# Four buffers instead of two for the sums and target rows of an edge tile, and the scatter one tile later in the queue

## Chip, cores and metric

One core of one Trainium2 chip. The metric is device time in microseconds (us) for one execution of the whole kernel; each kernel is run several times and the median is given.

## What is computed

A graph layer over 50,000 nodes and 50,000 edges, features of 160 floats (64 scalars and 32 vectors of 3). Cut to what matters:

```python
h = relu(layernorm(x))                                  # [50000, 160]
xj = h[dst]                                             # a gather by edge
m0 = s @ Wm_ss * dist + (v . r) @ Wm_vv + s @ Lm_s      # message, scalar part
m1 = (s @ Wm_sv) x r + (v @ Wm_vs) * dist + v @ Lm_v    # message, vector part
agg = segment_sum(concat(m0, m1), src, 50000)           # a scatter-add by edge
out = x + h + update(h, agg)                            # products of node and sum
```

`src` and `dst` were sorted together by `dst`, so neighbouring edges read neighbouring rows of `x`, and write rows of `agg` that lie anywhere.

## The kernel before

It is written engine by engine with semaphores, in two parts that follow each other: `edges`, with 100 tiles of 500 edges (125 partitions x 4), and `nodes`, with 100 tiles of 500 nodes, which starts when every scatter has landed. The change touches `edges` alone, which ends about 1810 us into the span.

One edge tile n goes through these steps; each engine runs its own written-out order of them, one "body" per tile, and works on several tiles at different stages in a body. There are 8 bodies written out, then a hardware loop of 4 bodies a round (`Fori`, so that buffer numbers are constants), then the end.

- **SyncE** (SP) loads `dst_i` (L310, 3 tiles ahead), `xn` (L315, 500 rows of x for the node table, 312.5 KB; waits for the `hn` of ScalarE two tiles back), `src_i`, `row_i` and `at` (L332 to L334), and stores the node table from `ht` (L322, L325).
- **GpSimd** (POOL) issues the indirect DMAs: four gathers a tile, `xg<-x,dst_i` (L379), and four scatters that add into the table, `agg<-total,to_i` (L394). They are interleaved two by two. Before the first of the four scatters of a tile it waits for `total_ready`, `index_ready` and `added`: all scatters of the tile ahead must have landed, since two adds to one row may not overlap. At the start it also fills `agg` with zeros (L142), and the first scatter waits for that.
- **VectorE** (DVE) takes the layernorm statistics of `xn` and of the gathered `xg` (L435, L438), finishes the messages `msg` (L508 to L524), makes the table of equal sources `same` (L461), and in `index` (L488 `rank`, L491, L496 `to_i`) the target rows: the first edge of each source in a tile carries the tile's sum, the others go to a spare row.
- **ScalarE** (ACT) does the relus (`hg`, L573 and L574; `hn`, L583), copies products out of PSUM, and in `sum_out` copies the tile's sums from PSUM: `total<-acc` (L613).
- **TensorE** (PE) transposes (L656, L664), makes the products (L679 to L682) and sums messages with equal source: `acc<-msg,same` (L693).

`total` and `to_i` have two buffers, u = tile mod 2. So `sum_out` of tile n waits until the scatters of tile n-2 have landed (`added`, (n-1) x 64), and the write of `to_i` does as well. GpSimd's body n issues gathers of tile n+2 and scatters of tile n-3:

```python
for half in range(2):
    gather(n + 2, (v + 2) % NX, half)
    scatter(n - 3, 1 - u, half)
```

The bodies of VectorE and ScalarE handle `index(n - 3)` and `sum_out(n - 3)` after `scales(n)`, which needs the gather of tile n.

Of the kernel before, what the change touches and what calls it, by code (L numbers as in the profile page):

```python
# [14 lines left out]
R = 125  # L15
# [177 lines left out]
def edges(nc, ctx, N, ET, x, x_t, src_col, src_row, dst_col, attr_t, consts, agg, hs, hv, hp, ident, edge_w,  # L193
# [8 lines left out]
    def sb(name, shape, dt=F32):  # L202
        return ctx.enter_context(nc.sbuf_tensor(name, shape, dt))
# [35 lines left out]
    to_f = sb("to_f", [R, SUB])  # L239
    to_i = [sb(f"to_i{u}", [R, SUB], I32) for u in range(2)]  # L240
    total = [sb(f"total{u}", [R, SUB, D + SUB]) for u in range(2)]

# [43 lines left out]
    def under2(n):  # L286
        return isinstance(n, int) and n < 2
# [79 lines left out]
    def _(pool):  # L367
# [14 lines left out]

        def scatter(n, u, half):

            if half == 0:
                pool.wait_ge(total_ready, n + 1)
                pool.wait_ge(index_ready, n + 1)
                if is0(n):
                    table_clear(pool)
                else:  # L390
                    pool.wait_ge(added, n * 16 * SUB)
            started()
            for a in (2 * half, 2 * half + 1):
                pool.indirect_dma_start(agg, bass.IndirectOffsetOnAxis(ap=to_i[u][:, a:a + 1], axis=0),  # L394
                                        total[u][:, a, 0:D], None, compute_op=ALU.add)\
                    .then_inc(added, 16)
# [5 lines left out]
        def body(n, v):  # L402
            u = v % 2
            if isinstance(n, int) and n < 2:
                clear_some(pool, n * pieces // 2, (n + 1) * pieces // 2)
            for half in range(2):
                if not (isinstance(n, int) and n + 2 >= ET):
                    gather(n + 2, (v + 2) % NX, half)
                if not (isinstance(n, int) and n < 3):
                    scatter(n - 3, 1 - u, half)  # L410

        for n in range(2 * NX):
            body(n, n % NX)
        with pool.Fori(2, ET // NX - 1) as i:
            for v in range(NX):
                body(i * NX + v, v)
        for n in range(ET - NX, ET + 3):
            body(n, n % NX)
# [3 lines left out]
    def _(dve):  # L422
# [57 lines left out]

        def index(n, u):


            dve.wait_ge(total_ready, n + 1)
            dve.wait_ge(key_step, n * 5 + 5)
            flat = total[u][:, :, :].rearrange("p a f -> p (a f)")
            counts = flat[:, D:D + (D + SUB + 1) * (SUB - 1) + 1:D + SUB + 1]
            nc.vector.tensor_tensor(rank[:, :], own[u][:, :], counts,  # L488
                                    ALU.add).then_inc(index_step, 1)
            dve.wait_ge(index_step, n * 2 + 1)  # L490
            nc.vector.scalar_tensor_tensor(out=to_f[:, :], in0=rank[:, :], scalar=1.0, in1=to_spare[u][:, :],  # L491
                                           op0=ALU.min, op1=ALU.mult).then_inc(index_step, 1)
            dve.wait_ge(index_step, n * 2 + 2)
            if not under2(n):
                dve.wait_ge(added, (n - 1) * 16 * SUB)
            nc.vector.tensor_tensor(to_i[u][:, :], to_f[:, :], col_f[u][:, :], ALU.add).then_inc(index_ready, 1)  # L496

# [37 lines left out]
        def body(n, v):  # L535
# [8 lines left out]
            if runs(n - 3):  # L544
                index(n - 3, 1 - u)
            if runs(n):
# [12 lines left out]
    def _(act):  # L559
# [48 lines left out]

        def sum_out(n, u):
            act.wait_ge(summed, n + 1)  # L610
            if not under2(n):
                act.wait_ge(added, (n - 1) * 16 * SUB)
            nc.scalar.activation(total[u][:, :, :], acc[0:R, :, 0:D + SUB], ACT.Copy).then_inc(total_ready, 1)  # L613

# [10 lines left out]
        def body(n, v):  # L625
# [5 lines left out]
            if runs(n - 3):  # L631
                sum_out(n - 3, 1 - u)
            if runs(n - 1):
# [687 lines left out]
```

## Time and profile before

| | |
|---|---|
| median of 3 runs | 6918.07 us (6914.68 to 6924.16) |
| the profiled execution | 6927.71 us, span 6925.9 us |
| granted TensorE clock, mean | 0.972 |
| edge part | the first 1810 us or so of the span |
| busy in the span | PE 6455.0, DVE 6024.1, ACT 1661.8, POOL 5686.3 us |

In the rows below, PE is TensorE, PEld its weight loads, DVE VectorE, ACT ScalarE, POOL GpSimd, SP SyncE (SPq: its DMA issues). A group of instructions is named by its line in the kernel, its output and its inputs. The time of an indirect DMA on POOL is the time in which GpSimd makes its descriptors, not the transfer. "Idle" is the time before an instruction in which its engine did nothing, with what ended it; "issue" means that the profile shows nothing that it waited for.

### The profile page before, as it was taken

To read this page: it belongs to the slowest core of one execution; us is meant where nothing else is said; L and a number is where in the kernel's file an instruction comes from. 1 tells how busy PE (TensorE), PEld (TensorE's weight loads), DVE (VectorE), ACT (ScalarE), POOL (GpSimd) and SP (SyncE) were. 2 spreads that over 40 slices of the span, in tenths; PEclk is the share of its full clock that TensorE was granted. 3 is DMA by queue.
4 is the path that set the end of the run, shared out by engine and by line. 5 is a ranking of instruction groups with operands and counts; after the bars stand their busy time and mean duration, and the time that the engine had idled before them with its cause. 6 is when DMAs were issued, how large, how long until landed. Compare 5 with 4: busy or idle time off the path is not lost.

```text
span 6925.9 us, 129413 instructions
## 1 busy us (share of the span) xinstructions
PE 6455.0 (93%) x42600; PEld 3418.5 (49%) x42600; DVE 6024.1 (87%) x9732; ACT 1661.8 (24%) x3606; POOL 5686.3 (82%) x2830
## 2 busy tenths in 40 slices
PE   3888888888699999999999999999999999999999
PEld 3888888888433433334343343433334343343433
DVE  4777777777499999999999999999999999999998
ACT  3555555555111111111111111111111111111111
POOL 3777777777588888888888888888888888888888
PEclk7999999989799999999999999999999999999999
DMA  7555555555443433434344343433434344343442
GB/s 263 110 110 110 109 110 111 109 108 109 84 107 85 102 93 90 104 83 105 89 96 98 84 108 86 100 94 89 105 83 105 89 94 100 83 107 87 99 95 58
DMA packets 461032, 701.23 MB, mean 101 GB/s; under 512 B 203468, under 2 KB 386108, under 8 KB 444748
## 3 DMA queue, kind: packets, MB, share of 16 engines
q1 hardware_dynamic: 258876, 602.06, 36.5%
q0 software_dynamic: 202000, 97.69, 8.5%
q14 instruction: 132, 1.08, 0.0%
q8 instruction: 24, 0.39, 0.0%
HBM read 542.16 MB, written 156.12 MB: 101 GB/s over the span
## 4 chain that ended last, share of the span: by engine, by line
PE 65%; DVE 6%; issue 2%; DMA 0%; DVEq 0%; POOL 0%; SPq 0%; POOLq 0%
PE U L1122 22%; PE U L1138 19%; PE ring L1095 10%; PE ring L1058 6%; DVE P L1022 5%; PE prep L1172 2%; PE prep L1075 2%; PE ring L1057 2%; PE prep L1058 1%; PE prep L1173 1%; PE U L1127 1%; PE prep L1057 0%; DMA s_a<-h_scalars 0%; DVE VP L1022 0%; PE U L1160 0%
## 5 line engine op out<-in xcount | busy, mean ns | idle before, releaser
L920 POOL TENSOR_TENSOR G<-s_a,s_b 128x1000 f32<-128x1000 f32 x1000 | 2334.6, 2349 | 364.5 <-PE U L1138 347.8
L1122 PE MATMUL U<-P,sum_w 128*32 128x500 f32 x9600 | 1645.7, 589 | 106.4 <-DVE P L1022 106.4
L1022 DVE TENSOR_TENSOR VP<-ring,v_a 128x1000 f32<-128x1000 f32 x1200 | 1389.2, 1192 | 264.2 <-PE ring L1058 183.6
L1022 DVE TENSOR_TENSOR P<-ring,v_b 128x1500 f32<-128x1500 f32 x800 | 1368.7, 1711 | 143.0 <-PE ring L1095 142.8
L1022 DVE TENSOR_TENSOR P<-ring,v_a 128x1500 f32<-128x1500 f32 x800 | 1366.2, 1708 | 7.0 <-PE ring L1095 7.0
L1160 PE MATMUL U<-VP,w_vv 128*32 128x500 f32 x2400 | 1220.8, 590 | 0.0
L1138 PE MATMUL U<-G,w_ss 128*32 128x500 f32 x8000 | 1094.8, 588 | 7.2 <-POOL G L920 7.2
L394 POOL DMA_INDIRECT agg<-total,to_i x400 | 817.3, 2043 | 277.8 <-DMA agg<-total,to_i 137.3
L930 POOL TENSOR_TENSOR VP<-VP 128x1000 f32<-128x1000 f32 x400 | 941.2, 2353 | 31.4
L927 POOL TENSOR_TENSOR VP<-VP 128x1000 f32<-128x1000 f32 x400 | 937.0, 2343 | 22.6 <-DVE VP L1022 22.5
L693 PE MATMUL acc<-msg,same 125*125 125x164 f32 x3200 | 784.4, 400 | 1.1 <-ACT total L613 1.1
L693 PEld LDWEIGHTS acc<-msg,same 125*125 125x125 f32 x3200 | 752.9, 324 | 1.3 <-issue 1.3
L1122 PEld LDWEIGHTS U<-P,sum_w 128*32 128x32 f32 x9600 | 308.1, 109 | 865.5 <-issue 441.2
L1022 DVE TENSOR_TENSOR P<-ring,s_a 128x2000 f32<-128x2000 f32 (+1 forms) x400 | 683.7, 1709 | 0.0
L973 ACT ACTIVATE s_b<-prep 128x500 f32<-128x500 f32 x300 | 176.4, 588 | 2041.1 <-PE prep L1057 2041.1
L379 POOL DMA_INDIRECT xg<-x,dst_i x400 | 509.3, 1273 | 191.0 <-issue 124.3
L1138 PE MATMUL U<-P,w_ss 128*32 128x500 f32 x4800 | 581.0, 586 | 0.0
L1095 PE MATMUL ring<-parts,w_vs 128*128 128x500 f32 x1600 | 544.8, 421 | 0.0
L679 PE MATMUL lin<-edge_w,turned 128*125 128x256 f32 x800 | 294.2, 453 | 259.5 <-DVE msg L508 259.4
L1095 PE MATMUL ring<-h_parts,w_sv 128*128 128x500 f32 x1600 | 511.5, 401 | 0.0
L1138 PEld LDWEIGHTS U<-G,w_ss 128*32 128x32 f32 x8000 | 231.3, 109 | 494.1 <-issue 484.9
L1095 PEld LDWEIGHTS ring<-parts,w_vs 128*128 128x128 f32 x1600 | 261.6, 188 | 431.8 <-issue 327.9
(98 smaller groups left out, 8010.3 us busy)
## 6 DMA issues: line engine op xcount, KB each, us to landing
s_a<-h_scalars SPq DMA_DIRECT2D x200, 1000.0 KB, 16.0
v_a<-h_vectors SPq DMA_DIRECT2D x400, 375.0 KB, 6.6
agg<-zeros POOLq DMA_DIRECT2D x25, 1262.5 KB, 40.9
xn<-x SPq DMA_DIRECT2D x100, 312.5 KB
A<-agg SPq DMA_DIRECT2D x100, 312.5 KB
X<-x SPq DMA_DIRECT2D x100, 312.5 KB
out<-O SPq DMA_DIRECT2D x100, 312.5 KB
h_parts<-h_high_low SPq DMA_DIRECT2D x100, 250.0 KB, 8.0
```

The source lines that it names most:

```text
L379: pool.indirect_dma_start(xg[v][:, a, :], None, x, bass.IndirectOffsetOnAxis(ap=dst_i[v][:, a:a + 1], axis=0))\
L394: pool.indirect_dma_start(agg, bass.IndirectOffsetOnAxis(ap=to_i[u][:, a:a + 1], axis=0), total[u][:, a, 0:D], None, compute_op=ALU.add)\
L693: ins = nc.tensor.matmul(acc[0:R, a, 0:D + SUB], same[u][:, b, a:T:SUB], msg[u][:, b, :], start=(b == 0), stop=(b == SUB - 1))
L920: nc.gpsimd.tensor_tensor(G[g % 2][:, :, :], s_a[u][:, j0:j0 + JG, :], s_b[:, k - KS_G, :].unsqueeze(1).broadcast_to((128, JG, T)), ALU.mu ...
L927: nc.gpsimd.tensor_tensor(vp[:, 0, :, :], vp[:, 0, :, :], vp[:, 1, :, :], ALU.add)\
L930: nc.gpsimd.tensor_tensor(vp[:, 0, :, :], vp[:, 0, :, :], vp[:, 2, :, :], ALU.add)\
L1022: nc.vector.tensor_tensor(out, ring[n % NR][:, 0:T].unsqueeze(1).broadcast_to((128, out.shape[1], T)), b, ALU.mult).then_inc(made, 1)
L1058: return nc.tensor.matmul(to, sel[c % 2], parts[u][:, 1 + c // 2, :], start=True, stop=True)
L1095: ins = nc.tensor.matmul(to, w[:, half, 128 * k:128 * k + 128], frm, start=(half == 0), stop=(half == 1))
L1122: return nc.tensor.matmul(to, w, moving, start=start, stop=(at == stops[g] and end))
L1138: ins = nc.tensor.matmul(to, w[:, V * half:V * half + V], p[:, m, :], start=False, stop=(at == stops[m % 2] and m >= size - 2))
L1160: return nc.tensor.matmul(to, w[:, V * half:V * half + V], moving, start=(n == first_ride and not half), stop=(n == last_ride))
```

## The change

`total` and `to_i` get four buffers each, v = tile mod 4 (NX is 4). The two waits that guard their reuse move with that: `sum_out` of tile n and the write of `to_i` now wait for the scatters of tile n-4. And GpSimd scatters tile n-4 in its body n, not tile n-3, so that its queue ends one body later. Transfers, arithmetic and the wait between the scatters of one tile and the next stay as they are.

```diff
-    to_i = [sb(f"to_i{u}", [R, SUB], I32) for u in range(2)]
-    total = [sb(f"total{u}", [R, SUB, D + SUB]) for u in range(2)]
+    to_i = [sb(f"to_i{v}", [R, SUB], I32) for v in range(NX)]
+    total = [sb(f"total{v}", [R, SUB, D + SUB]) for v in range(NX)]
...
         def body(n, v):
-            u = v % 2
...
-                if not (isinstance(n, int) and n < 3):
-                    scatter(n - 3, 1 - u, half)
+                if not (isinstance(n, int) and n < NX):
+                    scatter(n - NX, v, half)
...
-        for n in range(ET - NX, ET + 3):
+        for n in range(ET - NX, ET + NX):
             body(n, n % NX)
...
-            if not under2(n):
-                dve.wait_ge(added, (n - 1) * 16 * SUB)
-            nc.vector.tensor_tensor(to_i[u][:, :], to_f[:, :], col_f[u][:, :], ALU.add).then_inc(index_ready, 1)
+            if not (isinstance(n, int) and n < NX):
+                dve.wait_ge(added, (n - NX + 1) * 16 * SUB)
+            nc.vector.tensor_tensor(to_i[v][:, :], to_f[:, :], col_f[u][:, :], ALU.add).then_inc(index_ready, 1)
...
-        def sum_out(n, u):
+        def sum_out(n, v):
             act.wait_ge(summed, n + 1)
-            if not under2(n):
-                act.wait_ge(added, (n - 1) * 16 * SUB)
-            nc.scalar.activation(total[u][:, :, :], acc[0:R, :, 0:D + SUB], ACT.Copy).then_inc(total_ready, 1)
+            if not (isinstance(n, int) and n < NX):
+                act.wait_ge(added, (n - NX + 1) * 16 * SUB)
+            nc.scalar.activation(total[v][:, :, :], acc[0:R, :, 0:D + SUB], ACT.Copy).then_inc(total_ready, 1)
```

GpSimd's queue at its start: the last gathers before the first scatter of all (the one that waits for `table_zero`). The name xg holds for all four buffers, and dst_in1 and dst_in2 are the loads of the indices of tiles 5 and 6.

```order
 L379 DMA xg<-x,dst_i 125x160 x3
 L379 DMA xg<-x,dst_i 125x160 [waits dst_in1,h_ready]
+L379 DMA xg<-x,dst_i 125x160 x3
+L379 DMA xg<-x,dst_i 125x160 [waits dst_in2,h_ready]
 L379 DMA xg<-x,dst_i 125x160
 L394 DMA agg<-total,to_i 50500x160 [waits table_zero,total_ready,index_ready]
```

The second half of tile 5's gathers and the first half of tile 6's now stand ahead of the first scatter.

GpSimd's queue at its end: the last gathers stand above these rows, and below them come the scatters of tiles that have no gather between them any more, four in a row each.

```order
 L379 DMA xg<-x,dst_i 125x160 x2
 L394 DMA agg<-total,to_i 50500x160 x2
+L394 DMA agg<-total,to_i 50500x160 [waits added,total_ready,index_ready]
+L394 DMA agg<-total,to_i 50500x160 x3
 L394 DMA agg<-total,to_i 50500x160 [waits added,total_ready,index_ready]
 L394 DMA agg<-total,to_i 50500x160 x3
```

One more tile than before is scattered with nothing between its scatters.

## Rows read from the trace of the kernel before

**Rows 1.** The page: span, and busy time of each engine.

```profile
span 6925.9 us, 129413 instructions
PE 6455.0 (93%) x42600; PEld 3418.5 (49%) x42600; DVE 6024.1 (87%) x9732; ACT 1661.8 (24%) x3606; POOL 5686.3 (82%) x2830
```

**Rows 2.** Busy time by stretch: window, length, then each engine, PEclk, DMA share, GB/s.

```profile
1000.00:1700.00 700.00, 617.35 (x3327) 588.11 (x3327) 539.16 (x2655) 395.13 (x960) 550.51 (x332) 0.93 0.57 109
```

**Rows 3.** Groups of POOL, 300 to 1700 us: shapes, count | busy us, mean ns | idle before.

```profile
L394 POOL DMA_INDIRECT agg<-total,to_i x332 | 678.0, 2042 | 197.1 <-DMA agg<-total,to_i 116.9 <-issue 80.1
L379 POOL DMA_INDIRECT xg<-x,dst_i x333 | 424.3, 1274 | 101.4 <-issue 101.4
```

**Rows 4.** Waits, 300 to 1700 us: who for whom, us in total, times, longest us.

```profile
ACT total L613 <- DMA agg<-total,to_i: 186.5, 66, 4.5
...
DVE stats L438 <- DMA xg<-x,dst_i: 162.9, 75, 5.2
...
DVE msg L515 <- issue: 67.3, 21, 4.4
...
DVE rank L488 <- ACT total L613: 33.3, 37, 2.1
```

**Rows 5.** POOL's queue in order of time, one tile of the loop: start, us, instruction, [idle before].

```profile
1011.74 2.00 POOL L394 DMA_INDIRECT agg<-total,to_i  x1 [0.30 <-issue]
...
1015.62 1.24 POOL L379 DMA_INDIRECT xg<-x,dst_i  x1 [0.30 <-issue]
1017.89 2.02 POOL L394 DMA_INDIRECT agg<-total,to_i  x1 [1.03 <-DMA agg<-total,to_i]
```

**Rows 6.** The start, in order of time, all engines, up to the first scatter.

```profile
114.18 1.21 POOL L379 DMA_INDIRECT xg<-x,dst_i  x1 [66.68 <-DMA dst_i<-dst]
...
127.95 1.74 ACT L583 ACTIVATE hn<-xn,shift,rstd 125x160 f32<-125x160 f32 x4
...
128.82 0.48 SPq L310 DMA_DIRECT2D dst_i<-dst  x1
...
137.54 0.16 DVE L496 TENSOR_TENSOR to_i<-to_f,col_f 125x4 int32<-125x4 f32 x1
...
138.69 2.08 POOL L394 DMA_INDIRECT agg<-total,to_i  x1 [21.78 <-DVE to_i L496]
```

**Rows 7.** The end of the edge part, in order of time, POOL and ACT.

```profile
1736.36 2.00 POOL L394 DMA_INDIRECT agg<-total,to_i  x1 [0.30 <-issue]
...
1742.73 1.98 POOL L394 DMA_INDIRECT agg<-total,to_i  x1 [4.37 <-DMA agg<-total,to_i]
...
1782.74 0.72 ACT L613 ACTIVATE total<-acc 125x656 f32<-125x656 f32 x1 [12.42 <-DMA agg<-total,to_i]
...
1797.09 1.98 POOL L394 DMA_INDIRECT agg<-total,to_i  x1 [4.44 <-DMA agg<-total,to_i]
```

**Rows 8.** SP in order of time: the load of xn in the tile of rows 5.

```profile
1008.87 0.29 SPq L315 DMA_DIRECT2D xn<-x  x1
```

**Rows 9.** A tile with a late load of xn, in order of time, all engines.

```profile
912.68 1.00 DVE L438 BATCH_NORM_STATS2 stats<-xg 125x6 f32<-125x160 f32 x4 [4.95 <-DMA xg<-x,dst_i]
...
918.72 1.22 PE L679 MATMUL lin<-edge_w,turned 128*125 128x256 f32 x2 [4.57 <-DVE msg L508]
...
927.06 2.00 POOL L394 DMA_INDIRECT agg<-total,to_i  x1 [0.30 <-issue]
...
928.47 0.29 SPq L315 DMA_DIRECT2D xn<-x  x1
...
934.89 2.02 POOL L394 DMA_INDIRECT agg<-total,to_i  x1 [2.72 <-DMA agg<-total,to_i]
```

**Rows 10.** Busy time in two stretches: that tile's products, and the same products after rows 5.

```profile
918.60:923.20 4.60, 4.48 (x16) 4.11 (x17) 4.20 (x13) 1.87 (x4) 3.69 (x4) 0.50 0.56 93
...
1018.70:1021.00 2.30, 2.30 (x19) 2.19 (x17) 1.28 (x7) 1.57 (x4) 2.00 (x2) 1.00 0.32 42
```

**Rows 11.** DMA issues by size: the load of xn.

```profile
xn<-x SPq DMA_DIRECT2D x100, 312.5 KB
```

More of the change, by code:

```diff
@@ L381, in gather, with scatter @@
                     .then_inc(gathered[v], 16)
-        def scatter(n, u, half):
+        def scatter(n, v, half):
             if half == 0:
@@ L393, in scatter @@
             for a in (2 * half, 2 * half + 1):
-                pool.indirect_dma_start(agg, bass.IndirectOffsetOnAxis(ap=to_i[u][:, a:a + 1], axis=0),
-                                        total[u][:, a, 0:D], None, compute_op=ALU.add)\
+                pool.indirect_dma_start(agg, bass.IndirectOffsetOnAxis(ap=to_i[v][:, a:a + 1], axis=0),
+                                        total[v][:, a, 0:D], None, compute_op=ALU.add)\
                     .then_inc(added, 16)
@@ L479, in count, with index @@
                 .then_inc(key_step, 1)
-        def index(n, u):
+        def index(n, v):
+            u = v % 2
             dve.wait_ge(total_ready, n + 1)
             dve.wait_ge(key_step, n * 5 + 5)
-            flat = total[u][:, :, :].rearrange("p a f -> p (a f)")
+            flat = total[v][:, :, :].rearrange("p a f -> p (a f)")
             counts = flat[:, D:D + (D + SUB + 1) * (SUB - 1) + 1:D + SUB + 1]
@@ L544, in body @@
             if runs(n - 3):
-                index(n - 3, 1 - u)
+                index(n - 3, (v + 1) % NX)
             if runs(n):
@@ L631, in body @@
             if runs(n - 3):
-                sum_out(n - 3, 1 - u)
+                sum_out(n - 3, (v + 1) % NX)
             if runs(n - 1):
```

## The prediction, made before any run of the changed kernel

> **What bounds the kernel now.** I read the page first. TensorE is busy for 93% of the span and GpSimd for 82% [rows 1], but these are averages over two parts with different limits, and the change lies in the edge part alone. So I read a stretch from the middle of that part next [rows 2]: of 700 us TensorE is busy for 617, GpSimd for 551 and VectorE for 539, and the granted clock is 0.93. No engine looks full, so the busy shares do not name the bound.
>
> The groups of GpSimd do [rows 3]. From 300 to 1700 us it makes 332 scatters, which are 83 tiles in 1400 us, or 16.87 us a tile. Its busy time is (678.0 + 424.3) / 83 = 13.28 us a tile and its idle time (197.1 + 101.4) / 83 = 3.60 us, together the whole 16.87. All of this idle time is of two kinds: "issue", which stands before each indirect DMA, mostly as 0.30 us, and a wait for `agg<-total,to_i`, which is GpSimd's own earlier scatter: 116.9 us, or 1.41 us a tile. No row there has GpSimd waiting for `total`, `to_i`, an index load or a relu. So in the loop GpSimd waits for nobody but itself, and its queue sets the period.
>
> The queue in order of time shows what that wait is [rows 5]. The last scatter of a tile ends at 1011.74 + 2.00 = 1013.74, two gathers follow, and the first scatter of the next tile starts at 1017.89, 4.15 us after that end. The transfer must land first, and the two gathers cover 2 x 1.56 = 3.12 us of it; 1.03 is left as a wait.
>
> The other engines have slack. VectorE works for 539.16 / 700 x 16.87 = 13.0 us of a tile, and in the stretch it waits 162.9 us (1.96 a tile) for gathered rows [rows 4]. ScalarE waits 186.5 us, 2.25 a tile, before `total<-acc`, for scatters to land [rows 4]. That is the wait that the added buffers remove, and it is the largest on that list.
>
> **The change, part by part.** *The buffers.* ScalarE's wait of 2.25 us a tile goes, since the scatter of four tiles back landed a tile ago or more even though scatters now run a tile later. What was behind it on ScalarE is `row_f`, `col_f`, `ht`, the relus, and through `total` VectorE's `rank`. But `rank` waits for `total` only 33.3 us in all, 0.40 a tile [rows 4]; the rest of ScalarE's wait was hidden under VectorE's messages. So 0.40 us a tile is what reaches VectorE, and it ends in a longer wait for the next gather, whose time GpSimd sets. Value on the path: nothing, and its cover is GpSimd's period of 16.87 against VectorE's 13.0 us of work. If that cover were gone, VectorE's 0.40 a tile would count as it stands.
>
> *The scatter one tile later, in the loop.* A tile still has four gathers and four scatters in the same alternation, with the same wait on the tile ahead. No instruction is added that takes time. What GpSimd waits for (its own landing) is the same. Nothing.
>
> *The start.* The first scatter starts at 138.69, right behind `to_i` of tile 0, written at 137.54 [rows 6]. Now three pairs of gathers stand ahead of it where one stood since 114.18: the second half of tile 5 and the first half of tile 6, four indirect DMAs more at 1.27 + 0.30, some 6.3 us. Tile 5's can run from 117 on. Tile 6's need its index load, issued at 128.82, and the relu of tile 2, done when the `hn` that begins at 127.95 does. If the load lands within 4 us, they are through by 136, ahead of 138.69. So the first scatter starts when it did. The bounds are 0 and +3 us (tile 6's pair on the path); I take 0, as `to_i` is the later by 1 to 3 us.
>
> *The end.* From the first scatter on, GpSimd's queue is the path up to the end of the edge part. In it one tile's gathers less stand between scatters (they ran at the start), and one tile more is scattered alone. Between the scatters at 1742.73 and 1797.09 lie four tiles alone: 54.36 / 4 = 13.59 us each [rows 7]. An interleaved tile takes 16.87 [rows 3]. Gain 3.3 us. It is less than the gathers' 6.3 us since half of them lay under the landing: alone, the scatter waits 4.37 [rows 7] in place of 1.03. The last tile's sums do not gate this: their copy had waited 12.42 us for its buffer [rows 7]. The bounds are -6.3 (gathers at their full time) and 0.
>
> The Trainium skill ("DMA: Bandwidth & Descriptors", section "Anatomy of one DMA — SWDGE (gpsimd) path") gives such a DMA about 2.0 us of fixed time plus its bytes. By that rule the landing would lie wholly under the two gathers, a tile alone would take some 2 us less than 13.59, and the gain at the end would be about 5 us, an estimate from that page. The trace disagrees: 4.15 and 4.37 us, so I go by the rows.
>
> *What the shift does to the landing.* This is the one open price. The wait on the landing is 1.03 us in the tile of rows 5, but 2.72 at 934.89 [rows 9]. What differs is the load of `xn`, 312.5 KB [rows 11]: it is issued at 1008.87, that is 4.87 us before the last scatter's descriptors are done [rows 5, 8], and in the other tile at 928.47, only 0.59 us before their end at 929.06 [rows 9]. Late loads fall on the landing scatter. The slope is (2.72 - 1.03) / (4.87 - 0.59) = 0.39 us per us. `xn` is loaded once ScalarE has done a relu that follows VectorE's index step. If the 0.40 us of `rank` moves it earlier by as much, the wait shrinks by 0.16 us a tile, and over the 94 tiles that stay interleaved by 15 us. Against it: where VectorE had waited 4.95 us for gathered rows, TensorE stood idle for 4.57, its clock fell to 0.50 (1.2 GHz) and its products took twice as long, 4.6 us in place of 2.3 [rows 9, 10], and so that load was late. Longer waits for gathers make that more frequent. I take a third of the gain, 5 us. The bounds are -36 us ((1.41 - 1.03) x 94, every tile like that of rows 5) and +123 (every tile like that of rows 9, the far end).
>
> **Sum.** 0 + 0 + 0 - 3.3 - 5 = -8.3 us. The profiled execution took 6927.7 us, so 6919.4; the median of the runs is 9.6 us lower, and gives **6910 us**. Its own range, with the third between -15 and +12, is 6900 to 6927. A measurement of this kernel can tell about 0.2% from no change, 14 us, so the forecast itself reads as the same.
>
> **The rivals.**
>
> *The clean landing.* With four buffers VectorE, ScalarE and SyncE follow GpSimd's gathers in one fixed phase, and `xn` always comes early. For it: in the tile of rows 5 that phase exists, and it is the landing that now throws the engines off it. Against it: the cold products come from waiting for gathers, which goes up. All 94 waits at 1.03: -36 - 3.3, so 6879 us.
>
> *The cold phase, slower.* The place is TensorE behind VectorE's `stats<-xg`. The mean wait there goes from 1.96 toward 2.36 us as the `rank` wait goes. If every second tile becomes one like that of rows 9, the mean landing wait is (1.03 + 2.72) / 2 = 1.88, against 1.41 now: +0.47 x 94 = +44, with the end's -3.3 some +41 us, 6959 us. It decides from a mean gather wait of about 2.5 us on (half of the tiles at 4.95). For it: the tile of rows 9. Against it: a cold tile makes VectorE late, which shortens its next wait, so that the cold tiles limit themselves, and prompt scatters shorten the gathers' distance too. [...]
>
> *The wait was real.* If ScalarE's 2.25 us a tile were on the path, some 94 x 2.25 = 212 us would go: about 6703 us. Rows 3 speak against it: GpSimd has no idle time left that others could give back. That the change does nothing at all (both ends of the queue gated by something else) lies within the forecast's range.
>
> **How the numbers follow.** Forecast 0.70, clean landing 0.13, cold phase 0.13, the real wait 0.02, anything else 0.02. Faster by over 0.2% (below 6904 us): the clean landing, the real wait, and the quarter of the forecast where the landing gains most of its 15 us, in all 0.32. Slower by over 0.2% (above 6932 us): the cold phase, 0.13. The same: 0.55. The range goes from 6886 to 6934 us: it takes in the forecast's own, most of the way to the clean landing, and the mild part of the cold phase.
>
> **What the profile after would show.** Right: ScalarE's wait for `agg<-total,to_i` before `total` is gone; VectorE's for `xg` is longer, by about the 0.40; GpSimd's busy and "issue" time a tile are unchanged, and its whole period is again only its own; the first scatter starts within 1 us of 138.7; five distances of 13.6 us stand between scatters at the end, not four; the edge part ends 3 to 10 us earlier. Wrong: a row in which GpSimd waits for `total`, an index load or a relu; a first scatter behind 142; a wait on the landing whose mean is under 1.2 or over 1.6 us a tile; a granted clock in the middle that is off 0.93 by more than 0.03.

## The result, and the profile after

| | before | after |
|---|---|---|
| median | 6919.02 us (6914.01 to 6924.16, 6 runs) | 6948.93 us (6937.74 to 6963.32, 6 runs) |
| ratio, with 95% interval | 1 | 1.0044 [1.0031, 1.0057] |
| the profiled execution | 6927.71 us, span 6925.9 | 6946.81 us, span 6945.0 |
| last scatter of the edge part issued | 1809.17 us | 1826.45 us |

The change makes the kernel 30 us slower (0.44%), where 6910 us was forecast with a range up to 6934. The two profiled executions lie only 19.1 us apart, since the one before was 8.7 us above its median; of these 19.1 us, 17.3 lie in the edge part. So the profiles account for two thirds of the 30 us. I read it in the same order as before: GpSimd's groups, its waits, then its queue at the start, in the loop and at the end.

GpSimd's groups after, from 300 to 1700 us:

```profile
L394 POOL DMA_INDIRECT agg<-total,to_i x329 | 670.5, 2038 | 211.6 <-DMA agg<-total,to_i 135.4 <-issue 76.2
L379 POOL DMA_INDIRECT xg<-x,dst_i x328 | 420.9, 1283 | 100.0 <-issue 97.5 <-ACT hg L574 2.4
```

In 1400 us there are three scatters less than in [rows 3]. One of them takes what it took (2038 ns, 2042 before), "issue" is what it was, and only the wait for `agg<-total,to_i` grew, from 116.9 to 135.4 us, which is 1.65 us a tile in place of 1.41. The 2.4 us for the relu are eight gathers with the usual 0.30 us before each.

The waits after, 300 to 1700 us:

```profile
DVE stats L437 <- DMA xg<-x,dst_i: 183.9, 75, 6.9
...
POOL agg L394 <- DMA agg<-total,to_i: 135.4, 81, 3.6
ACT col_f L623 <- DVE to_i L496: 125.1, 82, 3.4
ACT total L613 <- PE acc L693: 115.6, 46, 3.6
...
DVE msg L515 <- issue: 71.3, 21, 5.1
ACT total L613 <- DMA agg<-total,to_i: 39.0, 20, 3.4
DVE rank L488 <- ACT total L613: 20.0, 22, 2.1
```

ScalarE's wait for scatters fell from 186.5 to 39.0 us, and VectorE's for `total` from 33.3 to 20.0. VectorE's wait for gathered rows went from 162.9 to 183.9 [rows 4]. The 39.0 us are a label and not a wait for that landing: in the changed kernel the copy of a tile's sums needs the scatters of four tiles back, and GpSimd issues the second half of the gathers that ScalarE's body needs only after these have landed. Two other waits of ScalarE, `col_f` for `to_i` and `total` for `acc`, grew by 121 us together. Before, from 300 to 1700 us, they were:

```profile
ACT col_f L623 <- DVE to_i L496: 60.8, 83, 2.3
ACT total L613 <- PE acc L693: 58.5, 17, 3.7
```

So most of ScalarE's idle time did not go away. It now ends when VectorE or TensorE is done, and no longer at a landing.

The granted clock after, in the stretch of [rows 2] (its columns too):

```profile
1000.00:1700.00 700.00, 611.54 (x3299) 584.60 (x3299) 532.91 (x2629) 390.99 (x947) 545.39 (x330) 0.92 0.55 108
```

The start, in order of time, with the two last gathers ahead of the first scatter:

```profile
114.68 1.21 POOL L379 DMA_INDIRECT xg<-x,dst_i  x1 [67.15 <-DMA dst_i<-dst]
...
131.42 1.24 POOL L379 DMA_INDIRECT xg<-x,dst_i  x1 [10.98 <-DMA dst_i<-dst]
132.96 1.21 POOL L379 DMA_INDIRECT xg<-x,dst_i  x1 [0.30 <-issue]
138.03 0.16 DVE L496 TENSOR_TENSOR to_i<-to_f,col_f 125x4 int32<-125x4 f32 x1
139.58 2.07 POOL L394 DMA_INDIRECT agg<-total,to_i  x1 [5.40 <-issue]
```

The gathers of tile 6 are through at 134.2. The first scatter starts 1.4 us behind the end of `to_i` (1.0 us in [rows 6]) and 0.9 us later than before; the profile names nothing that released it.

The end, POOL: the first scatters of tiles 94, 95, 98 and 99, and one stall.

```profile
1747.55 1.98 POOL L394 DMA_INDIRECT agg<-total,to_i  x1 [4.61 <-DVE to_i L496]
...
1761.46 1.98 POOL L394 DMA_INDIRECT agg<-total,to_i  x1 [4.80 <-DVE to_i L496]
...
1801.19 1.98 POOL L394 DMA_INDIRECT agg<-total,to_i  x1 [4.30 <-DMA agg<-total,to_i]
...
1809.29 1.99 POOL L394 DMA_INDIRECT agg<-total,to_i  x1 [3.83 <-issue]
...
1817.61 1.98 POOL L394 DMA_INDIRECT agg<-total,to_i  x1 [4.05 <-DMA agg<-total,to_i]
```

From 1747.55 on each tile stands alone: (1801.19 - 1747.55) / 4 = 13.4 us each, and one more of 16.4 with the stall of 3.83 us, which the kernel before has inside its last tile. The profile puts the first two waits down to `to_i`, but that ended only 0.05 and 0.27 us before these scatters, and their 4.61 and 4.80 us are of the size of the other landings.

To find where the time went I cut GpSimd's queue at the first scatters of tiles 0, 5 and 93, in the timeline of each kernel:

| us | first scatter | tile 0 to 5 | tile 5 to 93 | tile 93 to the end |
|---|---|---|---|---|
| before | 138.7 | 88.1 | 1482.5 | 99.9 |
| after | 139.6 | 88.7 | 1502.4 | 95.7 |
| difference | +0.9 | +0.6 | +20.0 | -4.2 |

The end gave about what was forecast, and the loop took five times that back. One number carries the loop. I call **the landing** the time from the end of a tile's last scatter on GpSimd to the start of the next tile's first; over the 89 landings that end at the first scatters of tiles 5 to 93 its mean went from 4.59 to 4.80 us, and 0.21 x 88 = 18.5 of the 20.0 us are that. A tile of the changed kernel in which it is long, POOL and SP in order of time:

```profile
923.26 2.00 POOL L394 DMA_INDIRECT agg<-total,to_i  x1 [0.30 <-issue]
...
924.29 0.29 SPq L315 DMA_DIRECT2D xn<-x  x1
...
931.98 2.05 POOL L394 DMA_INDIRECT agg<-total,to_i  x1 [3.59 <-DMA agg<-total,to_i]
```

The load of `xn` is issued 0.97 us before the end of the last scatter (925.26), and the next scatter starts 6.72 us behind that end; in [rows 5, 8] the load came 4.87 us before it, and the landing took 4.15. Sorted by how long before that end the load is issued:

| load issued before the end | before: mean landing, us (tiles) | after |
|---|---|---|
| 3.5 us and more | 4.23 (52) | 4.36 (43) |
| 1.5 to 3.5 us | 4.85 (28) | 4.87 (31) |
| less than 1.5 us, or after it | 5.88 (9) | 5.93 (15) |

Two things changed. The load's place spreads more (standard deviation 1.98 us against 1.35, with nearly the same mean, 3.39 against 3.56 us ahead), so there are more late ones. And **the floor**, the landing with an early load (first row), is 0.13 us longer. With the tile counts of after and the three means of before, the mean landing would be 4.72 us: 0.13 of the 0.21 us are the spread, and the other 0.08 are longer landings in the rows themselves. Both were put to the chip.

### The profile page after: what moved, and what is told of

Its sections match the earlier page's. It is cut to its first block, busy times and chain, and to the rows that moved or that the text cites. A ratio compares the mean times of both kernels' runs of the same rounds, so it can differ in the third digit from the quotient of the medians.

```text
span 6945.0 us, 129431 instructions
## 1 busy us (share of the span) xinstructions
PE 6450.7 (93%) x42600; PEld 3424.7 (49%) x42600; DVE 6029.3 (87%) x9732; ACT 1661.2 (24%) x3606; POOL 5691.7 (82%) x2830
## 4 chain that ended last, share of the span: by engine, by line
PE 65%; DVE 6%; issue 2%; DMA 0%; DVEq 0%; POOL 0%; SPq 0%; POOLq 0%
PE U L1122 22%; PE U L1138 19%; PE ring L1095 10%; PE ring L1058 6%; DVE P L1022 5%; PE prep L1172 2%; PE prep L1075 2%; PE ring L1057 2%; PE prep L1058 1%; PE prep L1173 1%; PE U L1127 1%; DVE VP L1022 0%; PE prep L1057 0%; DMA s_a<-h_scalars 0%; PE U L1160 0%
## 5 line engine op out<-in xcount | busy, mean ns | idle before, releaser
L1122 PE MATMUL U<-P,sum_w 128*32 128x500 f32 x9600 | 1646.7, 590 | 107.1 <-DVE P L1022 107.1
## 6 DMA issues: line engine op xcount, KB each, us to landing
xn<-x SPq DMA_DIRECT2D x100, 312.5 KB
A<-agg SPq DMA_DIRECT2D x100, 312.5 KB
X<-x SPq DMA_DIRECT2D x100, 312.5 KB
out<-O SPq DMA_DIRECT2D x100, 312.5 KB
```

What stands on the lines that cost most here:

```text
L1122: return nc.tensor.matmul(to, w, moving, start=start, stop=(at == stops[g] and end))
```

## The experiments

Each ratio is to the kernel before on the same chip, in the same rounds, with its 95% interval. "Loop" is the time from the first scatter of tile 5 to that of tile 93, and "floor" as above, from the timeline of one profiled execution, which can lie up to 10 us off the kernel's median. The expectations name the kernels by the names in the headings.

| kernel | ratio | loop, us | floor, us | mean landing, us |
|---|---|---|---|---|
| before | 1 | 1482 | 4.23 | 4.59 |
| after | 1.0044 [1.0031, 1.0057] | 1502 | 4.36 | 4.80 |
| b_buffers_only | 1.0016 [1.0006, 1.0025] | 1495 | 4.18 | 4.71 |
| a_anchor | 1.0033 [1.0021, 1.0045] | 1504 | 4.39 | 4.81 |
| a_xn4 | 1.0025 [1.0016, 1.0034] | 1499 | 4.37 | 4.77 |
| b_xn4 | 1.0010 [1.0001, 1.0019] | 1495 | 4.25 | 4.71 |
| b_place | 0.9999 [0.9989, 1.0008] | 1477 | 4.22 | 4.53 |
| b_pad | 0.9996 [0.9987, 1.0005] | 1479 | 4.21 | 4.56 |
| b_xnq | 0.9949 [0.9935, 0.9963] | 1449 | 4.19 | 4.22 |
| a_xnq | 0.9972 [0.9962, 0.9983] | 1464 | 4.37 | 4.41 |
| b_buffers_hold | 1.0004 [0.9995, 1.0013] | 1479 | 4.27 | 4.56 |
| b_more | 1.0003 [0.9994, 1.0012] | 1485 | 4.36 | 4.60 |
| a_more | 1.0021 [1.0012, 1.0030] | 1489 | 4.25 | 4.67 |
| a_turn | 1.0105 [1.0089, 1.0120] | 1546 | none early | 5.33 |
| b_buffers_more | 1.0026 [1.0016, 1.0035] | 1502 | 4.29 | 4.81 |
| a_anchor_more | 0.9999 [0.9990, 1.0008] | 1472 | 4.25 | 4.52 |
| a_more8 | 1.0031 [1.0017, 1.0045] | 1511 | 4.36 | 4.89 |
| b_late | 1.0039 [1.0026, 1.0052] | 1522 | (see text) | 4.99 |
| b_timed | 0.9949 [0.9936, 0.9963] | 1443 | none early | 4.13 |
| a_timed | 0.9960 [0.9946, 0.9973] | 1444 | none early | 4.13 |

### Four buffers, the scatter at its old place (b_buffers_only)

```diff
-                    scatter(n - NX, v, half)
+                    scatter(n - 3, (v + 1) % NX, half)
```

> Four buffers for total and to_i, but the scatter stays three tiles behind in GpSimd's queue. Phase theory (ScalarE's wait for the landing before the copy of the sums kept the load of xn at one distance from the scatters; without it that load wanders and falls on a landing scatter more often): as slow as the change or nearly, 6935 to 6955 us, mean landing after the last scatter's descriptors 4.75 to 4.85 us against 4.59 before, spread (standard deviation) of the load's distance near 2.0 us against 1.35. Shift theory (the place of the scatter in the queue makes the landing longer): like before, 6919 +- 5, landing 4.6.

6933.22 us against 6921.16, a little under what the phase theory gave. About 11 of the 30 us (4 to 17 by the interval) come with the buffers alone, the part that the prediction costed at nothing. The landing's floor stays at 4.18 us, but the load's place spreads (1.71 us against 1.35), and 18 tiles have a late one in place of 9.

### The change, with ScalarE held as before (a_anchor)

```diff
-            if not (isinstance(n, int) and n < NX):
-                act.wait_ge(added, (n - NX + 1) * 16 * SUB)
+            if not (isinstance(n, int) and n < 3):
+                act.wait_ge(added, (n - 2) * 16 * SUB)
```

> The changed kernel, with the copy of the sums of tile n held until the scatters of tile n-3 have landed: the same moment of GpSimd's queue that it waited for before the change. Phase theory: the loop is as before, 16.85 us a tile, and the end's gain of 3 to 4 us is left, 6912 to 6920 us. Shift theory: stays slow, 6940 to 6955.

6945.01 us, within the error of the changed kernel. Its ScalarE waits for scatters again (198.6 us), so the lost wait can't be the whole cause. Nor did the wait alone bring the load back into place here: the spread is 1.68 us and 11 loads are late, against 1.98 and 15 in the changed kernel.

### More buffers for xn (a_xn4, b_xn4)

```diff
-    xn = [sb(f"xn{u}", [R, SUB, D]) for u in range(2)]
+    xn = [sb(f"xn{v}", [R, SUB, D]) for v in range(NX)]
...
-            if not under2(n):
-                sp.wait_ge(hn_ready, n - 1)
+            if not (isinstance(n, int) and n < NX):
+                sp.wait_ge(hn_ready, n - NX + 1)
```

> The changed kernel with four buffers for xn, so that its load waits for no relu and is issued right behind the load of dst_i. If late loads of xn are what lengthens the landing: they come at least 2.5 us before the end of the scatters' descriptors, the landing falls to 4.2 to 4.4, the loop to 16.5 to 16.65 us a tile, and the time to 6895 to 6910 us. If the landing is long for another reason (TensorE's low clock as such, the stores, the place of the buffers): 6940 to 6955, landing 4.8.

> The kernel before with four buffers for xn. Late loads as the cause: landing 4.2 to 4.4, 6893 to 6905 us. Otherwise 6919 +- 5.

The load no longer waits for a relu, and none is later than 1.5 us before the end. Yet the landing stays long, 4.77 and 4.71 us, so the distance to the end is not the whole story: the load now follows the stores of `ht` at once, and with 1.5 to 3.5 us to the end it costs more than before (5.42 and 5.39 us against 4.85). The first scatter starts 8 to 12 us earlier, which the loop gives back.

### Where the buffers lie, and where the code lies (b_place, b_pad)

```diff
-    to_i = [sb(f"to_i{u}", [R, SUB], I32) for u in range(2)]
-    total = [sb(f"total{u}", [R, SUB, D + SUB]) for u in range(2)]
+    to_i = [sb(f"to_i{v}", [R, SUB], I32) for v in range(NX)]
+    total = [sb(f"total{v}", [R, SUB, D + SUB]) for v in range(NX)]
```

and, by itself, one instruction more ahead of VectorE's loop:

```diff
+        nc.vector.memset(own[0][:, :], 0.0)
```

> The kernel before with room for four buffers of total and to_i, of which it uses two: every instruction as before, only addresses in SBUF differ. Layout theory (the place of the buffers makes scatters land later): 6935 to 6950 us, mean landing 4.75 or more. Otherwise 6921 +- 6, landing 4.6.

> The kernel before with one more small VectorE instruction ahead of its loop (a memset of a tile that is written again before use), which shifts all its later instructions in memory. Code theory (the stall of VectorE at its loop's branch, 3.2 us a round before, 3.8 to 4.5 in the slower variants, sets the phase and hangs on where the code lies): stall changes, 6930 to 6950 us. Otherwise 6921 +- 6 with a stall of 3.2 us.

Neither moves the time: 0.0001 and 0.0004 off, within the intervals. Their loops in the profiled executions are still 6 and 3 us shorter than that of the kernel before, so a few us between two loops in the table say nothing.

### A quarter of the load (b_xnq, a_xnq)

From tile 2 on only a quarter of each `xn` tile is loaded, so three quarters of the nodes don't enter `h`; all other work stays.

```diff
-            sp.dma_start(xn[u][:, :, :], x_t[n]).then_inc(nodes_in[u], 16)
+            some = SUB if under2(n) else 1
+            sp.dma_start(xn[u][:, 0:some, :], x_t[n][:, 0:some, :]).then_inc(nodes_in[u], 16)
```

> The kernel before, with a quarter of the load of xn from the third tile on (one row of four for each partition; the other three keep the rows of tiles 0 and 1, so the node table is computed from wrong rows: this leaves out 234 KB of load a tile). If SyncE's traffic is what lengthens the landing beyond 4.1 us: landing 4.15 to 4.3, 16.4 to 16.55 us a tile, 6883 to 6895 us. If the landing is the scatter's own: as before, 6921.

> The changed kernel with the same quarter of the load of xn from the third tile on, other rows left out in the same way. If the change is slow only because that traffic meets the scatters in a worse phase: as fast as b_xnq or up to 5 us faster (the end's gain), 6878 to 6893. If the scatter one tile later costs something by itself: 10 to 20 us slower than b_xnq.

6892.11 us (-36) and 6907.35 us. With the small load the landing hardly depends on its place: in b_xnq it is 4.19, 4.26 and 4.27 us in the three rows of the table of the section above. GpSimd's waits in b_xnq:

```profile
POOL agg L395 <- DMA agg<-total,to_i: 81.4, 75, 1.4
```

The longest wait is 1.4 us, where it was 3.1 before. So what makes a landing long is the 312.5 KB on top of it. But a_xnq keeps its distance of 15 us to b_xnq, with a landing 0.19 us longer on average, and in every row of that table: 0.19 x 88 = 17. ScalarE is not held in a_xnq either, but with the small load its phase has next to no price, so this is the second cause nearly by itself.

### Four buffers, and ScalarE held as before (b_buffers_hold)

```diff
-            if not (isinstance(n, int) and n < NX):
-                act.wait_ge(added, (n - NX + 1) * 16 * SUB)
+            if not (isinstance(n, int) and n < 2):
+                act.wait_ge(added, (n - 1) * 16 * SUB)
```

(against b_buffers_only)

> Four buffers of total and to_i, the scatter at its old place (three tiles back), and ScalarE's copy held to the landing that it waited for in the kernel before (tile n-2). Four buffers without the hold gave a ratio of 1.0016 (about +11 us). Theory R (that cost is the hold that ScalarE lost): the time goes back to the kernel before, 0.9995 to 1.0005, the mean landing (from the end of a tile's last scatter on GpSimd to the start of the next tile's first) goes from 4.71 back to 4.6 us or less. Rival (it is the four buffers, or VectorE's wait before to_i that went, not ScalarE's hold): the ratio stays at 1.0010 to 1.0025.

1.0004, the spread back at 1.23 us, the loop at 1479 us. The two ratios' intervals overlap, so this pair is not proof by itself; three more such pairs stand in the table of the three factors below.

### Four transfers more in GpSimd's queue (b_more, a_more), and eight (a_more8)

```diff
+            if isinstance(n, int) and n == 3:
+                nc.gpsimd.memset(more_i[:, :], 0).then_inc(more_set, 1)
+                pool.wait_ge(more_set, 1)
+                for a in range(4):
+                    pool.indirect_dma_start(more[:, a, :], None, x,
+                                            bass.IndirectOffsetOnAxis(ap=more_i[:, a:a + 1], axis=0))\
+                        .then_inc(more_in, 16)
```

(a_more8: `range(8)`)

> The kernel before with four more gathers (row 0 of x into a tile of its own) in GpSimd's queue ahead of the gathers of tile 5, where GpSimd idles for 66.7 us anyway. So every later transfer stands four places further on in the queue, as the scatters do against the gathers in the changed kernel. Theory Q (the place in the queue, counted from the start, makes the landing longer): ratio 1.0015 to 1.004, the landing's floor goes from 4.2 to 4.35 us. Theory L (the lag of four tiles does it, or something else of the change): ratio 0.9995 to 1.0007 and a floor of 4.2 us.

> The changed kernel with the same four more gathers at the same place. Theory Q: places in the queue are again those of another alignment (eight from the kernel before), so the time moves from the 1.004 of the changed kernel, perhaps back to 1.0005 to 1.002. Theory L: 1.003 to 1.005, as without them, with a floor of the landing of 4.35 us.

> The changed kernel with eight more gathers in place of four, a whole tile's number of transfers. Theory Q, with a pattern that repeats every eight transfers: the floor is again 4.35 us and the ratio 1.003 to 1.005, as in the changed kernel. Rival (more gathers at the start help in some other way, such as a later first scatter or another phase at the loop's entry): floor 4.25 us and 1.002 or less, as with four.

This is the run that I learned most from. Four gathers that nobody reads, issued where GpSimd idles, lift the floor of the kernel before from 4.23 to 4.36 us and lower that of the changed one from 4.36 to 4.25. Counted as transfers in GpSimd's queue ahead of the first scatter, against the kernel before: with 0 or 8 more the floor is 4.18 to 4.27 us (nine kernels), with 4 or 12 more it is 4.29 to 4.39 (seven kernels); the standard error of each is 0.01 to 0.04. (a_turn and the two kernels with a held load have no such tiles, and b_late has the stores behind its load.) A tile has eight transfers, so a shift by a tile changes nothing and a shift by half a tile does. The change is a shift by half a tile: its scatters stand four gathers further back. In time theory Q was half right: a_more is 0.0023 faster than the changed kernel and a_more8 as slow as it (1.0031), but b_more is no slower than the kernel before (1.0003), although its floor rose; its landings in the middle row were shorter (4.59 us, 4.85 before).

### Scatter ahead of gather in each half (a_turn)

```diff
-                if not (isinstance(n, int) and n + 2 >= ET):
-                    gather(n + 2, (v + 2) % NX, half)
                 if not (isinstance(n, int) and n < NX):
                     scatter(n - NX, v, half)
+                if not (isinstance(n, int) and n + 2 >= ET):
+                    gather(n + 2, (v + 2) % NX, half)
```

> The changed kernel with each half's scatters ahead of its gathers in GpSimd's body: the scatter is then three and a half tiles behind in place of four, half a tile of gathers less ahead of it. Theory L, if the cost grows with the distance between gathers and scatters: half of the cost of the lag, ratio about 1.002 to 1.003. Rival (a step: any lag beyond three has the whole of it, or it is the pair of gathers under the landing that matters): ratio 1.0035 to 1.006 or, if the pair matters and the second pair is the better one, 1.000 or less.

6999.51 us, far worse than either theory said. It moved more than one thing: SyncE's `row_i`, `at` and the stores of `ht` are now issued from 4.0 us before the scatters' end to 0.7 us behind it, where before they began some 5 us behind it. So it tells nothing about the lag; it is one more case of long landings (5.33 us) with much traffic on top of them.

### Completing the table (b_buffers_more, a_anchor_more)

The edits are those above, combined: four buffers with the four gathers, and the change with ScalarE held and the four gathers.

> Four buffers, the scatter at its old place (three tiles back), and the four more gathers at the start. With them the floor of the landing is 4.35 us in both lags; without, 4.21 (lag three) and 4.35 (lag four), so the floor follows the place of the scatters in GpSimd's queue. Theory Q+R (the change costs through ScalarE's lost hold and through that place, and they add up or reinforce each other): this kernel has both and is about as slow as the changed one, ratio 1.003 to 1.0045, floor 4.35 us. Theory L (the lag of four tiles has a price of its own): like the four buffers alone, 1.001 to 1.002, since the place cost the kernel before nothing (1.0003).

> The changed kernel with ScalarE's copy held to the landing of tile n-3 and with the four more gathers: the lag of four alone, with the other two causes taken away. Theory Q+R: about the kernel before less the gain at the end, ratio 0.999 to 1.0007, floor 4.21 to 4.26 us. Theory L: 1.002 to 1.0035.

GpSimd's waits in a_anchor_more, which scatters one tile later like the changed kernel:

```profile
POOL agg L398 <- DMA agg<-total,to_i: 107.1, 80, 2.9
```

107.1 us, less than the 116.9 of the kernel before, and a ratio of 0.9999. The first of the two came out between its expectations (1.0026), the second at that of Q+R. The three factors together:

| ratio | queue shifted by 0 or 8 | by 4 or 12 |
|---|---|---|
| scatter 3 tiles back, ScalarE held | 1 (before) | 1.0003 |
| 3 tiles back, not held | 1.0016 | 1.0026 |
| 4 tiles back, held | 0.9999 | 1.0033 |
| 4 tiles back, not held | 1.0021 | 1.0044 (after), 1.0031 |

Not holding ScalarE costs 0.0011 to 0.0023 in the four pairs, and in two of them the intervals lie apart (three tiles back and shifted by 4; four tiles back and shifted by 8). The shift by half a tile costs 0.0003 to 0.0034, with the intervals apart in both pairs of the later scatter. This takes 1.0044 for the last cell. With a_more8's 1.0031 in its place the shift costs 0.0010 there and the missing hold nothing (-0.0002), so neither is shown for that cell. The later scatter costs nothing in the left column (-0.0001, +0.0005), but up to 0.0030 in the right one. The load's spread goes the same way: with the later scatter and ScalarE held it is 1.68 us in the right column (a_anchor, 11 late loads) and 1.19 in the left one (a_anchor_more, 3 late loads).

### The load of xn two tiles ahead, behind the small loads (b_late)

On top of b_xn4:

```diff
-            if not (isinstance(n, int) and n + 1 >= ET):
-                load_nodes(n + 1, (v + 1) % NX)
             if runs(n):
                 load(n, u)
...
+            if not (isinstance(n, int) and n + 2 >= ET):
+                load_nodes(n + 2, (v + 2) % NX)
```

> The kernel before with four buffers of xn and its load moved in SyncE's queue behind the loads of src_i, row_i and at, some 5 us behind a tile's last scatter in place of 3.5 us ahead of it, two tiles ahead. A load of a quarter of xn gave a landing of 4.22 us whatever the phase, and 6892 us. If what costs is that the load falls on the landing scatter: landing flat at 4.2 us, ratio 0.993 to 0.996, and the first scatter at about 127 us in place of 139. Rival (SyncE's other transfers are then pushed into the next landing, or the load falls on gathers instead, whose wait on VectorE grows): 0.998 to 1.002.

1.0039: the rival's mechanism, at more than its 1.002. The load now stands inside one block of SyncE, and that block slid: `xn` is issued 8.2 us before the scatters' end on average and the last store 4.0 before it, so about 0.9 MB moves right ahead of the landing. In the 39 tiles with less than 8 us from the load to the end the landing is 5.83 us, in the 50 others 4.33, and 4.99 in the mean. A place in a queue is not a place in time.

### The load of xn held until the landing (b_timed)

```diff
             if not under2(n):
                 sp.wait_ge(hn_ready, n - 1)
+            if not (isinstance(n, int) and n < 2 * NX):
+                sp.wait_ge(added, (n - 5) * 16 * SUB)
             sp.dma_start(xn[u][:, :, :], x_t[n]).then_inc(nodes_in[u], 16)
```

> The kernel before, with SyncE's load of xn of tile n held until the scatters of tile n-6 have landed (from tile 8 on), so that it is issued some 4 us behind a tile's last scatter in place of 3.5 us ahead of it. Its reader, the statistics of xn, comes some 20 us behind the load, so about 12 are left. If it is the load under the landing that makes the landing long: landing 4.2 to 4.3 us in nearly all tiles, ratio 0.993 to 0.997. Rival (as when the load was moved behind src_i, row_i and at, 1.0039: the stores that follow are pushed back into the next landing, and the whole chain of VectorE and ScalarE slips): landing 4.6 us or more, ratio 0.999 to 1.005.

**6886.6 us (6885.91 to 6890.43), against 6920.17: faster than both kernels**, by one wait more and with the whole result computed. Its queue in a tile of the loop, and its waits for the landing from 300 to 1700 us:

```profile
1006.73 2.00 POOL L396 DMA_INDIRECT agg<-total,to_i  x1 [0.30 <-issue]
1009.04 1.26 POOL L381 DMA_INDIRECT xg<-x,dst_i  x1 [0.30 <-issue]
1010.61 1.24 POOL L381 DMA_INDIRECT xg<-x,dst_i  x1 [0.30 <-issue]
1011.95 0.29 SPq L317 DMA_DIRECT2D xn<-x  x1
1012.75 2.02 POOL L396 DMA_INDIRECT agg<-total,to_i  x1 [0.90 <-issue]
```

```profile
POOL agg L396 <- DMA agg<-total,to_i: 67.8, 67, 1.3
```

The load leaves 3.33 us behind the scatters' end in every tile (standard deviation 0.10), when they have landed, and the landing is 4.13 us on average. (4.59 - 4.13) x 88 = 40 us, and the loop is 39 us shorter.

### The same wait with the later scatter (a_timed)

a_anchor_more, with `added` at `(n - 6) * 16 * SUB` in that wait.

> The kernel of a_anchor_more (scatter four tiles back in four buffers, ScalarE held to tile n-3's landing, four more gathers at the start) with the load of xn held until the landing of tile n-7. The same wait gave 0.9949 in the kernel before. If with the three causes gone the change keeps only its gain at the end (4 us): 0.993 to 0.9955, landing 4.2 to 4.3 us. Rival (the lag has a small price of its own, or the cost of the extra gathers shows): 0.9955 to 0.998.

0.9960, in the rival's range, with an interval that reaches into the other. The loop is the same as in b_timed (1443.5 and 1443.2 us), and the end is 3.9 us shorter; what costs is the stretch from tile 0 to 5, 92.1 us against 85.4. That stretch is also long in a_more (92.5) and a_anchor_more (96.0), but in neither a_more8 (85.8) nor after (88.7); why, I did not find. With no load on the landing and the queue shifted by eight, the later scatter has no price in the loop.

## Why the prediction was wrong, by its own steps

- **What bounds the edge part**: right. GpSimd's busy time an instruction and its "issue" time are unchanged, and 18.5 of the loop's 20.0 us are the landing of its own scatters.
- **The buffers, at nothing**: wrong, by about 11 us. The reading that ScalarE's wait hid under other work held as far as it went. But the wait also set the moment at which ScalarE, and behind it the relu and SyncE's load, went on: once a tile, at a landing. Without it the load's place spreads (1.35 to 1.71 us in b_buffers_only, back to 1.23 in b_buffers_hold, though not in a_anchor), and since late loads cost more than early ones give back, spread alone makes the mean landing longer. The text had seen that late loads fall on the landing, and asked only where their mean would go.
- **The later scatter in the loop, at nothing**: wrong. It shifts GpSimd's scatters by half a tile's transfers against its queue, which lengthens the floor of the landing by 0.13 us. That is 11 us, or 0.0017, over the 88 tiles; the four pairs gave 0.0003 to 0.0034, so the floor is not all that the shift does. No row of the kernel before shows it.
- **The start, 0 (up to +3)**: +0.9 us, and `to_i` was later than the gathers of tile 6, as argued.
- **The end, -3.3**: -4.2 us, of the size and for the reason given. The estimate of about 5 us that the prediction drew from the Trainium skill ("DMA: Bandwidth & Descriptors", section "Anatomy of one DMA — SWDGE (gpsimd) path") left the interleaved tile at 16.87 us. By the same rule that tile would lose its wait of 1.41 us too, and the estimate would be about 4 us. The trace disagrees with the rule in both kernels: with a tile alone the wait for the landing is 4.37 us before [rows 7], and 4.05 to 4.80 us after.
- **The landing, -5 us**: this is the term that failed, in sign, and the two costs above are what it is made of. It took +20 us from tile 5 to 93, within the bounds of -36 and +123 but outside the +12 of its own range. Its mechanism was half there. The wait of VectorE for `total` did fall (33.3 to 20.0), but the load did not come earlier for it: its mean distance ahead of the scatters' end fell by 0.17 us. And the slope of 0.39 us per us, drawn through two tiles, was no line: flat up to 3.5 us before the end, then steep (4.23, 4.85, 5.88). A curve that bends up turns spread into cost; a line can't.
- **The cold phase**: its time (6959 us) came near, and it named the right wait and the right transfer. Its trigger is at work, but it is not what the change made worse. In 24 of 89 tiles before, the load follows `rank` by more than 8.6 us; between the two the granted clock is 0.75 there on average and 0.99 in the other tiles. The landing of these 24 is 5.27 us against 4.34, and all 9 late loads are among them. After, there are 21 such tiles, with 10 of the 15 late loads, and the granted clock of the stretch went only from 0.93 to 0.92. What grew lies ahead of that: the spread (standard deviation) from `rank` to the load stayed (0.87 and 0.84 us), and that from `rank` to the end of the scatters went from 0.74 to 1.66 us. In b_xnq such tiles are nearly as frequent (22%) and cost no landing time (4.24 us against 4.22), so it is the late load that costs and not the low clock.
- **The clean landing**: did not come from this change, but exists. b_timed has a fixed phase, a mean landing of 4.13 us and 6886.6 us; 6879 had been given for it.

By the signs listed ahead, ScalarE's wait for scatters is gone but for the label, the mean wait on the landing, 1.65 us, was just over the 1.6 that was to prove the forecast wrong, and VectorE's wait for `xg` grew (1.96 to 2.24 us a tile) as it said. At the end there were four distances of 13.4 us and one of 16.4, where five of 13.6 had been given, and the edge part ended 17.3 us later and not 3 to 10 earlier.

What stays open: why the place of the scatters in GpSimd's queue changes the landing; the trace shows when descriptors are made, not how they are spread. Why the later scatter costs 0.0030 in the right column with ScalarE held, beyond its floor: more loads are late there, but what makes them late is not shown. And the 4 to 8 us of tiles 0 to 5.

## What to carry to other kernels

A wait that no one behind it needs may still keep time for the transfers issued after it: before it is removed, look at what it releases and where that traffic falls. Where the bound is the landing of a transfer, measure it against when each large load is issued, in three or four bins and not with two tiles, and ask for the spread as well as for the mean. The cure is then to time the load by a wait on the landing itself; moving it in its queue (b_late) or giving it more buffers (b_xn4) leaves its time to others.

## What was not expected of the hardware

- A 312.5 KB load issued less than 1.5 us before the end of a tile's last scatter, or after it but before the landing, lengthens the landing from 4.2 to 5.9 us on average, up to 6.8 (before and after); one issued at 3.3 us behind it, when the scatters have landed, does not (4.13). The same load cut to a quarter adds less than 0.1 us (4.19 to 4.27).
- The landing depends on the position in GpSimd's queue, counted in transfers: four more make it 0.11 to 0.14 us longer in four pairs of kernels, with eight it is back at 4.25 us, and with twelve at 4.36 again.
- From the end of the descriptors of a tile's last scatter (125 rows) to the next tile's first scatter it takes 4.13 to 4.39 us on average even where the load is early or held, in all kernels that have such tiles.
- VectorE stands for 3.4 us on average, 21 times in 1400 us, at the first message instruction of each loop round ("DVE msg L515 <- issue", 71.3 us; 67.3 before [rows 4]). The profile names nothing that releases it. It does not set the time here: b_timed, the fastest kernel, has 99.5 us of it.
